# A graph network in one kernel: matrix frames ahead of row frames, part of a product between the last row frames

## The chip, the core and the metric

One NeuronCore of one Trainium2 chip. The metric is device time in microseconds (us), the median of the runs shown; lower is better. PE is TensorE, ACT ScalarE, DVE VectorE, POOL GpSimd, SP the sync engine, which here only issues DMAs.

## The reference, cut to what matters

A graph of 3125 nodes with 64 features, and 103125 edges sorted by their target `dst`. Four layers, each `x = layernorm(x + layer(x))`:

```python
x = _layernorm(x + L0(x, ...))   # sum over edges of x[src] @ weight[edge_type], 16 types
x = _layernorm(x + L1(x, ...))   # mean over edges of x[src], with x, times W.T, + b
x = _layernorm(x + L2(x, ...))   # sum over edges of edge_weight * x[src]
x = _layernorm(x + L3(x, ...))   # the same sum four times over, |differences| @ fc_w.T, prelu
```

So layer 1 is a product of x with a matrix of edge counts (3125 x 3125), layers 2 and 3 are five products with a matrix of summed edge weights.

## The kernel before, in words

**Start (0 to 78 us).** x is transposed on PE and multiplied with the 16 relation weights ("y units", `y_unit`, 26 of them); ACT and DVE copy the results out and SP stores them to the DRAM tensor `rel_rows`. The edge lists are loaded, turned by PE so that a tile of 128 edges is a column (`edges`), and DVE builds small tables: where each frame's nodes begin (`tab_q`, `tab_q2`, `tab_need`), read later by DVE and ACT with register loads (`range_of`), and a flag (`tab_flag`) that sends edge lists with too wide a spread to a general path, which is not taken here.

**Frames (78 to 1088 us).** A frame is four tiles of 128 edges; there are 806 tiles and 202 frames. Each frame has two parts.
- The *matrix part* adds the frame's edges to the two matrices. DVE builds one-hot selectors of the source (`sel_f`, L905) and keys of target and chunk (`key_b`, L908); ACT multiplies the keys with the edge weights (`key_w`, L661) and casts the selectors (L665); PE zeroes two PSUM banks with two matmuls of zeros (L1175) and multiplies selectors and keys (`frame_sums`, L1204), weights into one bank, counts into the other. DVE adds the frame's first node to the stage area (`first_node`, L877), ACT copies the rest, twice (`put_out`, L648 and L649: 950 elements each, both matrices), because the stage area is a ring of two node blocks with a pad. When a block of 125 nodes is complete (25 of them), SP stores it, ten DMAs, to `weights_t` and `counts_t` (L467).
- The *row part* is layer 0: POOL gathers 128 rows of `rel_rows` for each tile by indirect DMA (L571), DVE builds one-hot selectors of the target (`dsel`, L915), PE adds up the rows (`frame_rows`, L1214). Seven frames make a block of 28 tiles, whose sum is turned and added to the accumulator `acc` (L882 to L891, `block_turn`, L1186). POOL may run two blocks, 14 frames, ahead of PE (it waits on `rel_done`).

The loop (`step`) is a hardware loop of 14 passes with 14 frames each, and six frames after it. Matrix and row part of a frame follow each other on DVE and PE; PSUM banks 0 to 3 are used by the matrix parts in turn of two frames.

**After the frames (1088 us to the end).** First norm (`norm(0, ...)`, L1012 to L1023), x1 transposed (L1095), its own product with `wb_t` (L1267). Then the counts product: SP loads `counts_t` in 45 slices (9 groups of 3 node blocks, by 5 groups of 5 chunks) into a ring of five (L499), PE multiplies each (`column_group`, L1280), ACT copies each group's sum to `y_t` (L683), PE turns it (`by_nodes`, L1291). Second norm, then five products with `weights_t` of the same form, the last layer and the last norm. SP starts to load the counts when the last block is stored and the flag is read.

## Time and profile before

| | |
|---|---|
| median of 3 runs | 1713.93 us (1710.1 to 1722.79) |
| the profiled execution | 1713.2 us, span 1711.4 us |
| PE, matmuls | 1398.8 us busy (82%) |
| PE, weight loads | 948.2 us (55%) |
| DVE | 738.6 us (43%) |
| ACT | 861.7 us (50%) |
| POOL | 775.5 us (45%) |
| mean granted clock of PE | 0.894 |
| DMA | 307.41 MB, mean 180 GB/s |

### The profile page before, as it was taken

The page shows a single profiled execution, that of the slowest core. Times are in us where ns is not written, and L with a number is a line of the kernel's source. Part 1 is how long each engine was busy: PE and PEld are TensorE (multiplying, and loading weights), DVE is VectorE, ACT ScalarE, POOL GpSimd, SP SyncE. Part 2 cuts the span into 40 slices and gives each one's busy share as a digit, 9 for nine tenths or more (in the row PEclk, how much of TensorE's full clock was granted, in tenths as well). Part 3 has the DMA queues.
Part 4 walks back from the last instruction along what each step waited for, and adds up shares of the span by engine and source line. Part 5 has one row for each costly group of instructions (what it writes and reads, how often), then busy time and mean ns, then how long its engine had stood idle before and what let it go on. Part 6 is the DMA issues. An engine that isn't in the chain of part 4 may idle for free.

```text
span 1711.4 us, 28809 instructions
## 1 busy us (share of the span) xinstructions
PE 1398.8 (82%) x7998; PEld 948.2 (55%) x7999; DVE 738.6 (43%) x2909; ACT 861.7 (50%) x1568; POOL 775.5 (45%) x830
## 2 busy tenths in 40 slices
PE   6597968887868889696888878679699799999994
PEld 2275646665647667574666656523335355545464
DVE  3675657765747665574665757300200200000024
ACT  4386868876868777795887969400000100000002
POOL 1477777777777777777777777000000000000000
PEclk9697989989889887896988989689899899999996
DMA  8427759877676666675688759789997778788840
GB/s 241 154 44 108 110 81 127 129 110 109 97 107 101 103 102 101 103 117 87 102 122 115 110 89 133 97 360 421 394 419 304 284 289 337 288 337 313 331 190 19
DMA packets 236033, 307.41 MB, mean 180 GB/s; under 512 B 189606, under 2 KB 192890, under 8 KB 235866
## 3 DMA queue, kind: packets, MB, share of 16 engines
q1 hardware_dynamic: 207170, 278.54, 62.9%
q0 software_dynamic: 25792, 26.46, 9.0%
q10 hardware_dynamic: 2904, 0.94, 0.3%
q14 instruction: 154, 1.26, 0.3%
q8 instruction: 13, 0.21, 0.0%
HBM read 211.95 MB, written 93.91 MB: 179 GB/s over the span
## 4 chain that ended last, share of the span: by engine, by line
PE 33%; DVE 17%; DMA 16%; issue 12%; ACT 7%; DVEq 7%; SPq 3%; ACTq 3%; POOL 2%
PE ps L1280 17%; PE ps L1204 10%; DMA body<-weights_t 7%; DVEq L415 6%; DVE body L905 5%; DMA body<-counts_t 4%; DVE body L908 4%; ACT body L661 3%; DVE body L915 3%; ACTq L415 2%; SPq L467 2%; POOL body L571 2%; DMA body<-rel_rows,body 2%; ACT body L649 2%; PE ps L1291 2%
## 5 line engine op out<-in xcount | busy, mean ns | idle before, releaser
L571 POOL DMA_INDIRECT body<-rel_rows,body x806 | 769.5, 955 | 245.9 <-issue 241.0
L1204 PE MATMUL ps<-body 128*128 128x175 f32 (+5 forms) x2418 | 518.1, 370 | 171.5 <-ACT body L661 171.4
L1204 PEld LDWEIGHTS ps<-body 128*128 128x128 f32 (+1 forms) x2418 | 390.9, 177 | 333.4 <-ACT body L661 251.7
L1280 PE MATMUL ps<-body 128*64 128x375 f32 (+1 forms) x2700 | 455.3, 464 | 53.0 <-DVE body L1023 23.5
L661 ACT ACTIVATE body<-body 128x175 f32<-128x175 bf16 (+3 forms) x808 | 328.0, 478 | 215.1 <-DVE body L908 195.0
L1280 PEld LDWEIGHTS ps<-body 128*64 128x64 f32 x2700 | 213.0, 136 | 291.3 <-issue 172.9
L905 DVE TENSOR_SCALAR body<-body 128x128 f32<-128x128 f32 x808 | 184.1, 306 | 231.5 <-issue 224.2
L683 ACT COPY y_t<-ps 128x375 f32<-128x375 f32 (+2 forms) x54 | 24.2, 449 | 487.4 <-PE ps L1280 487.4
L908 DVE TENSOR_SCALAR body<-body 128x175 bf16<-128x175 f32 (+3 forms) x808 | 236.8, 354 | 0.0
L1214 PE MATMUL ps<-body 128*128 128x65 f32 x1612 | 217.4, 281 | 15.7 <-DMA body<-rel_rows,body 15.7
L1214 PEld LDWEIGHTS ps<-body 128*128 128x128 f32 x1612 | 212.6, 204 | 21.0 <-issue 15.6
L648 ACT COPY body<-ps 128x950 f32 x203 | 197.3, 972 | 20.5 <-DVE body L877 18.5
L649 ACT COPY body<-ps 128x950 f32 x203 | 197.1, 971 | 0.0
L915 DVE TENSOR_SCALAR body<-body 128x128 f32<-128x128 f32 x808 | 179.9, 300 | 0.0
L1065 DVE COPY body<-ps 128x1024 f32<-128x1024 f32 x4 | 4.9, 1224 | 309.1 <-PE ps L1280 309.1
L1175 PE MATMUL ps<-body 1*128 1x500 bf16 x407 | 124.6, 387 | 7.5 <-DVEq L865 7.5
L665 ACT CAST body<-body 128x512 bf16<-128x512 f32 x202 | 122.0, 604 | 0.0
L877 DVE TENSOR_TENSOR body<-body,ps 128x50 f32 x203 | 49.4, 243 | 150.2 <-PE ps L1204 136.9
L1042 DVE TENSOR_TENSOR x<-ps,rdeg 128x1600 f32<-128x1600 f32 x1 | 1.8, 1825 | 106.3 <-PE ps L1291 106.3
L1048 DVE TENSOR_TENSOR x<-ps,body 128x1600 f32<-128x1600 f32 x1 | 1.8, 1825 | 91.0 <-PE ps L1291 91.0
L1175 PEld LDWEIGHTS ps<-body 1*128 1x128 bf16 x407 | 22.6, 94 | 22.6 <-issue 8.3
L1115 PE MATMUL ps<-rel_sb,body 64*128 64x512 f32 x100 | 28.2, 676 | 6.7 <-DVE body L760 6.5
(166 smaller groups left out, 434.1 us busy)
## 6 DMA issues: line engine op xcount, KB each, us to landing
body<-weights_t SPq DMA_DIRECT2D x140, 937.5 KB, 8.5
weights_t<-body SPq DMA_DIRECT2D x120, 312.5 KB
counts_t<-body SPq DMA_DIRECT2D x120, 312.5 KB
body<-counts_t SPq DMA_DIRECT2D x40, 937.5 KB, 9.1
body<-rel_rows,body POOLq DMA_INDIRECT x806
rel_rows<-body SPq DMA_DIRECT2D x12, 1024.0 KB, 8.0
body<-weights_t_last SPq DMA_DIRECT2D x25, 312.5 KB, 4.8
weights_t_last<-body SPq DMA_DIRECT2D x5, 312.5 KB
```

The lines of the kernel that those rows point to most:

```text
L415: return eng.value_load(table[0:1, bass.ds(n, 1)], min_val=least, max_val=most)
L571: pool.indirect_dma_start(out=gathered[:, b % 2, G * k + s, 0:F], out_offset=None, in_=y_dram[:, :], in_offset=bass.IndirectOffsetOnAxis(a ...
L648: act.copy(stage[:, :, :, bass.ds(q + 1, FW - 1)], frame)
L649: act.copy(stage[:, :, :, bass.ds(q2 + 1, FW - 1)], frame).then_inc(evicted, 1)
L661: last = act.activation(key_w[:, b, KO[s]:KO[s] + KW[s]], key_b[:, b, KO[s]:KO[s] + KW[s]], ACT.Copy, scale=e_stage[:, half, G * k + s, 2:3])
L905: last = v.tensor_scalar(sel_f[:, b, s, :], iota_f[:, 0:P], e_stage[:, half, G * k + s, 0:1], None, ALU.is_equal)
L908: last = v.tensor_scalar(key_b[:, b, KO[s]:KO[s] + KW[s]], iota_f[:, CH * SUB[s][0]:CH * SUB[s][1]], e_stage[:, half, G * k + s, 1:2], Non ...
L915: last = v.tensor_scalar(dsel[:, b, s, :], iota_f[:, 0:P], e_stage[:, half, G * k + s, 3:4], None, ALU.is_equal)
L1175: return pe.matmul(ps[:, bank, 0:width], zero_row[0:1, 0:P], zero_row[0:1, 0:width], start=True, stop=False, skip_group_check=True)
L1204: last = pe.matmul(ps[:, 2 * b + m, CH * SUB[s][0]:CH * SUB[s][1]], sel[:, b, s, :], key[:, b, KO[s]:KO[s] + KW[s]], start=False, stop=(s ...
L1214: last = pe.matmul(ps[:, 6 + half, 0:D1], dsel[:, b, s, :], gathered[:, half, G * k + s, :], start=(k == 0 and s == 0), stop=(last_one and ...
L1280: last = pe.matmul(o, x[:, c, :], m[:, 0:blocks, ci, :], start=(c < 2), stop=(c >= CH - 2))
```

## The change

- A pass of the hardware loop has 16 matrix parts and 14 row parts (eight and seven in each half, the first matrix part of a half without a row part), 12 passes; then ten matrix parts with seven row parts. The matrices are then complete, and 27 row parts (blocks 25 to 28) remain.
- After two of these, the first norm is taken of the first 20 chunks of nodes (`FIRST_C`), whose sums are complete if block 25 begins at node 2500 or later (a new condition in the flag); x1 of these chunks is transposed and multiplied with `wb_t` between row parts; then 36 of the 45 slices of the counts product (the first four groups of chunks for all nine groups of nodes) are spread between the last 23 row parts. ACT copies the partial sums to `y_t`. After the last row part, the norm of the last five chunks, nine slices, which DVE adds to `y_t`, and `by_nodes`.
- x1t now lies where the stage area was, so ACT waits for the last store (`stage_free`) before it copies to it. SP's order of slices is `FIRST_ORDER`.
- The zeroing matmuls of `frame_sums` go: the first tile's matmul has start=True. (The three ahead of the loop stay.)
- ACT's second copy carries the weights alone (475 elements); DVE copies the counts' part in `first_node`.
- The three tables become one packed word (`tab_frame`), which `frame_values` loads and unpacks into place, pad place and block; DVE does so between L905 and L908.
- At the start: the dst load moves from ACT's queue to SP's, the type load from SP's to ACT's, 12 small weight loads from SP's to POOL's; edge transposes and bounds go between earlier y units; DVE copies four y units instead of seven.
- In the general path, POOL's last gathers come behind it.

```diff
+SF = 8
+ST = SF * G
+LOOPS = 12
+SUMS = 2 * SF * LOOPS
+ROWS = 2 * KF * LOOPS
+AHEAD = [0, 1, 1, 0, 1, 1, 0, 1, 1, 1]
+MID = NB - 4
+assert len(AHEAD) == NF - SUMS and sum(AHEAD) == KF and ROWS == KF * (MID - 1)
+
+
+FIRST_C = 20
...
+        def frame_values(eng, f):
+
+            packed = eng.value_load(tab_frame[0:1, bass.ds(f, 1)], min_val=512 * 32, max_val=512 * 32 * CH + 512 * 32 * 2)
+            return (nc.s_assert_within(eng.snap(packed % 512), FW, FW + RING - 1, skip_runtime_bounds_check_because="the table holds places in the ring"),
+                    nc.s_assert_within(eng.snap((packed // 512) % 32), 0, FW, skip_runtime_bounds_check_because="the table holds places in the pad"),
+                    eng.snap(packed // (512 * 32)))
...
-            sp.wait_ge(own_put, 1)
+            sp.wait_ge(own_put, 2)
...
+            for n, (g, cg) in enumerate(FIRST_ORDER):
+                sp.wait_ge(slice_used, n + 1)
+                if g == GROUPS - 1:
+                    sp.dma_start(ring[:, n % CG, 0:LASTB * SL], counts_t[1][cg]).then_inc(landed[n % CG], 16)
+                else:
+                    sp.dma_start(ring[:, n % CG, :], counts_t[0][g, cg]).then_inc(landed[n % CG], 16)
...
-                act.copy(stage[:, :, :, bass.ds(q2 + 1, FW - 1)], frame).then_inc(evicted, 1)
-
-            def frame_tables(f):
-                return range_of(act, tab_q, f + 1, FW + RING - 1), range_of(act, tab_q2, f + 1, FW)
-
-            def step(i, half, frames):
-                for k in range(frames):
-                    f = KF * i + k
-                    b = (KF * half + k) % 2
-                    q, q2 = frame_tables(f - 1)
-                    act.wait_ge(key_ready, f + 1)
-                    for s in range(G):
-                        last = act.activation(key_w[:, b, KO[s]:KO[s] + KW[s]], key_b[:, b, KO[s]:KO[s] + KW[s]], ACT.Copy,
-                                              scale=e_stage[:, half, G * k + s, 2:3])
-                    last.then_inc(keyw_ready, 1)
-                    act.wait_ge(self_ready, f + 1)
-                    act.copy(sel_b[:, b, :, :], sel_f[:, b, :, :]).then_inc(sel_ready, 1)
-                    if k == 3 and frames == KF:
-                        act.wait_ge(dsel_ready, KF * i + 1)
+                act.copy(stage[:, 0, :, bass.ds(q2 + 1, FW - 1)], frame[:, 0, :, :]).then_inc(evicted, 1)
...
+            norm(0, x1)
+            act.wait_ge(stage_free, 1)
+            for q in range(FIRST_C // 4):
+                x1_out(q)
+            for p in range(GROUPS):
+                width = LASTB * BLK if p == GROUPS - 1 else GN
+                act.wait_ge(slice_used, CG + (CG - 1) * (p + 1))
+                act.copy(y_t[:, p * GN:p * GN + width], ps[:, p % 2, 0:width]).then_inc(part_copied, 1)
+            norm(1, x1)
+            for q in range(FIRST_C // 4, -(-CH // 4)):
+                x1_out(q)
+            act.sem_inc(sum_copied, 2)
...
+            v.tensor_scalar(t_w[:, 2 * G + 3:2 * G + 4], dmin[0:1, NT * MID:NT * MID + 1], -1.0, float(PC * FIRST_C), ALU.mult, ALU.add)
...
+                v.tensor_tensor(a, a, ps[:, 2 * b:2 * b + 2, 0:CH], ALU.add)
+                v.tensor_copy(stage[:, 1, :, bass.ds(q2 + 1, FW - 1)],
+                              ps[:, 2 * b + 1, 0:FC].rearrange("p (d c) -> p c d", c=CH)[:, :, 1:FW]).then_inc(added, 1)
...
+            def frame_sums(f, b, half, s0):
+                v.wait_ge(win_done, f + 1)
+                for s in range(G):
+                    last = v.tensor_scalar(sel_f[:, b, s, :], iota_f[:, 0:P], e_stage[:, half, s0 + s, 0:1], None, ALU.is_equal)
+                last.then_inc(self_ready, 1)
+                q, q2, need = frame_values(v, f)
+                for s in range(G):
+                    last = v.tensor_scalar(key_b[:, b, KO[s]:KO[s] + KW[s]], iota_f[:, CH * SUB[s][0]:CH * SUB[s][1]],
+                                           e_stage[:, half, s0 + s, 1:2], None, ALU.is_equal)
+                last.then_inc(key_ready, 1)
+                first_node(f - 1, 1 - b, q, q2, need)
...
+            block_rows(MID, (0, 1))
+            norm(0, acc[:, 0:CH, 0:F], x1, x1).then_inc(x1_first, 1)
+            block_rows(MID, range(2, 6))
+            v.wait_ge(own_put, 1)
+            v.wait_ge(x1_first, 1)
+            for a, b, bank in ((0, 8, 2), (8, 16, 3), (16, FIRST_C, 5)):
+                own_add(a, b, ps[:, bank, 0:F * (b - a)].rearrange("p (c f) -> p c f", f=F))
+            v.wait_ge(own_added, 3)
+            v.tensor_tensor(cur[:, 0:FIRST_C, :], ln_c[:, 0:FIRST_C, :], bias.to_broadcast([P, FIRST_C, F]), ALU.add).then_inc(own_read, 1)
+            block_rows(MID, (6,))
+            for b in range(MID + 1, NB):
+                block_rows(b, range(frames_of(b)))
+            block_out(NB - 1, 0, NB, LAST_F)
+            c0 = range_of(v, tab_c0, NB, CH - 1)
+            block_add(NB - 1, c0)
+            v.wait_ge(acc_added, NB + 2)
+            v.wait_ge(own_read, 1)
+            norm(1, acc[:, 0:CH, 0:F], x1, x1).then_inc(x_ready, 1)
...
-                zero(2 * b, FC)
-                zero(2 * b + 1, FC)
...
-                                         start=False, stop=(s == tiles - 1), skip_group_check=True)
+                                         start=(s == 0), stop=(s == tiles - 1), skip_group_check=True)
...
+            with pe.Fori(0, LOOPS) as it:
+                for j in range(2 * SF):
+                    half, k = j // SF, j % SF - 1
+                    frame_sums(2 * SF * it + j, j % 2, G)
+                    if k >= 0:
+                        i = 2 * it + half
+                        if k == 2:
+                            block_turn(i - 1)
+                        frame_rows(i, half, k, KF * i + k, (KF * half + k) % 2, 16 * G * it + 16 * G, G, k == KF - 1)
...
+            def slice_sums(n):
+                g, cg = FIRST_ORDER[n]
+                blocks = LASTB if g == GROUPS - 1 else GB
+                pe.wait_ge(landed[n % CG], 16 * (n // CG) + 16)
+                m = ring[:, n % CG, :].rearrange("p (b c d) -> p b c d", b=GB, d=BLK) if blocks == GB else \
+                    ring[:, n % CG, 0:LASTB * SL].rearrange("p (b c d) -> p b c d", b=LASTB, d=BLK)
+                ends = (0, FIRST_C) if cg < CG - 1 else (FIRST_C, CH)
+                for ci in range(CI):
+                    c = cg * CI + ci
+                    o = ps[F * (c % 2):F * (c % 2) + F, g % 2, 0:blocks * BLK].rearrange("p (b d) -> p b d", d=BLK)
+                    last = pe.matmul(o, x1[:, c, :], m[:, :, ci, :], start=(c < ends[0] + 2), stop=(c >= ends[1] - 2))
+                last.then_inc(slice_used, 1)
+            rest = [(b, k) for b in range(MID, NB) for k in range(frames_of(b))]
+            for b, k in rest[0:2]:
+                rows_of(b, k)
+            pe.wait_ge(x1_first, 1)
+            for q in range(FIRST_C // 4):
+                x1_turned(q)
+            for b, k in rest[2:4]:
+                rows_of(b, k)
+            pe.wait_ge(x1t_copied, FIRST_C // 4)
+            own(0, FIRST_C, lambda c: ps[:, (2, 3, 5)[c // 8], F * (c % 8):F * (c % 8) + F])
             pe.wait_ge(y_end_set, 1)
+            early = (CG - 1) * GROUPS
+            for i, (b, k) in enumerate(rest[4:]):
+                for n in range(early * i // len(rest[4:]), early * (i + 1) // len(rest[4:])):
+                    if n % (CG - 1) == 0 and n >= 2 * (CG - 1):
+                        pe.wait_ge(part_copied, n // (CG - 1) - 1)
+                    slice_sums(n)
+                rows_of(b, k)
+            block_turn(NB - 1)
...
+            pe.wait_ge(x_ready, 1)
+            for q in range(FIRST_C // 4, -(-CH // 4)):
+                x1_turned(q)
+            pe.wait_ge(part_copied, GROUPS)
+            for n in range(early, len(FIRST_ORDER)):
+                p = n - early
+                pe.wait_ge(sum_copied, p + 1)
+                if p == 2:
+                    pe.wait_ge(x1t_copied, -(-CH // 4))
+                    own(FIRST_C, CH, lambda c: ps[:, 7, F * (c - FIRST_C):F * (c - FIRST_C) + F])
+                if p == GROUPS - 1:
+                    pe.wait_ge(own_read, 1)
+                    by_nodes(0, wa2_t[:, :], 0, FIRST)
+                slice_sums(n)
...
+            pool.dma_start(l1_rows[:, 0, :], l1_w[:, 0:F]).then_inc(w_loaded, 16)
...
-            load_edges(sp, type_in, typ_i, typ_loaded, 2)
+            load_edges(sp, dst_in, dst_i, dst_loaded, 3)
```

## Rows read from the trace of the kernel before

**Rows 1.** The page's groups: line, engine, names, count | busy us, mean ns | idle before it.
```profile
L571 POOL DMA_INDIRECT body<-rel_rows,body x806 | 769.5, 955 | 245.9 <-issue 241.0
...
L1214 PE MATMUL ps<-body 128*128 128x65 f32 x1612 | 217.4, 281 | 15.7 <-DMA body<-rel_rows,body 15.7
...
L649 ACT COPY body<-ps 128x950 f32 x203 | 197.1, 971 | 0.0
...
L1175 PE MATMUL ps<-body 1*128 1x500 bf16 x407 | 124.6, 387 | 7.5 <-DVEq L865 7.5
```

**Rows 2.** Busy us of each engine in two stretches, then PE clock, DMA share, GB/s.
```profile
80.00:1087.00 1007.00, 820.93 (x4551) 639.69 (x4551) 627.30 (x2740) 784.15 (x1443) 753.66 (x792) 0.88 0.69 103
450.00:480.00 30.00, 26.88 (x166) 20.87 (x165) 22.50 (x99) 26.77 (x50) 22.69 (x25) 0.99 0.90 129
```

**Rows 3.** Timeline of an ordinary frame: start us, us, what, [idle before it].
```profile
600.35 1.27 DVE L908 TENSOR_SCALAR body<-body 128x175 bf16<-128x175 f32 x4
...
601.61 0.25 DVE L877 TENSOR_TENSOR body<-body,ps 128x50 f32 x1
601.65 1.62 ACT L661 ACTIVATE body<-body 128x175 f32<-128x175 bf16 x4 [0.25 <-DVE body L908]
601.77 1.03 DVE L915 TENSOR_SCALAR body<-body 128x128 f32<-128x128 f32 x4
...
603.21 0.89 DVE L905 TENSOR_SCALAR body<-body 128x128 f32<-128x128 f32 x4 [0.42 <-issue]
...
603.33 2.24 PE L1204 MATMUL ps<-body 128*128 128x175 f32 x12 [0.53 <-ACT body L661]
...
604.02 1.34 DVE L908 TENSOR_SCALAR body<-body 128x175 bf16<-128x175 f32 x4
...
605.42 1.61 ACT L661 ACTIVATE body<-body 128x175 f32<-128x175 bf16 x4
...
607.09 2.24 PE L1204 MATMUL ps<-body 128*128 128x175 f32 x12 [0.16 <-ACT body L661]
```

**Rows 4.** Timeline at the start of the loop's second pass.
```profile
148.08 0.97 DVE L905 TENSOR_SCALAR body<-body 128x128 f32<-128x128 f32 x4 [10.52 <-issue]
...
151.83 4.22 PE L1204 MATMUL ps<-body 128*128 128x175 f32 x12 [4.42 <-ACT body L661]
```

**Rows 5.** Timeline from the last frame to the step after the counts product.
```profile
1079.89 0.88 DVE L905 TENSOR_SCALAR body<-body 128x128 f32<-128x128 f32 x4 [0.38 <-issue]
...
1087.29 0.98 ACT L649 COPY body<-ps 128x950 f32 x1
...
1098.20 5.34 PE L1095 MATMUL ps<-ident,body 128*64 128x128 f32 x25 [10.85 <-DVE body L1023]
...
1103.98 9.40 PE L1267 MATMUL ps<-wb_t,body 64*128 64x64 f32 x50 [0.44 <-ACT body L703]
...
1117.21 86.13 SPq L499 DMA_DIRECT2D body<-counts_t  x40
1121.80 8.94 PE L1280 MATMUL ps<-body 128*64 128x375 f32 x40 [8.42 <-DMA body<-counts_t]
...
1223.58 1.82 DVE L1042 TENSOR_TENSOR x<-ps,rdeg 128x1600 f32<-128x1600 f32 x1 [106.28 <-PE ps L1291]
```

**Rows 6.** The page's groups: two copies out of PSUM.
```profile
L683 ACT COPY y_t<-ps 128x375 f32<-128x375 f32 (+2 forms) x54 | 24.2, 449 | 487.4 <-PE ps L1280 487.4
...
L1065 DVE COPY body<-ps 128x1024 f32<-128x1024 f32 x4 | 4.9, 1224 | 309.1 <-PE ps L1280 309.1
```

**Rows 7.** Timeline of the start: SP's small loads, its first store, the first frame.
```profile
17.13 0.58 SPq L441 DMA_DIRECT2D body<-l_w  x1
...
23.98 28.53 SPq L456 DMA_DIRECT2D rel_rows<-body  x13
...
78.46 1.02 DVE L905 TENSOR_SCALAR body<-body 128x128 f32<-128x128 f32 x4 [2.28 <-issue]
```

**Rows 8.** Groups by line: the matmuls that turn the counts product's sums.
```profile
L1291 PE MATMUL ps<-wa_t,y_t 128*128 128x64 f32 x50 | 6.0, 277 | 0.4 <-ACT y_t L683 0.4
```

More of the change, by code:

```diff
@@ L564, in _, with gather @@
             pool.memset(gathered[:, :, :, F:D1], 1.0).then_inc(ones_set, 1)
-            for b in range(NB):
+            def gather(b):
                 for k in range(frames_of(b)):
@@ L573, in _ @@
                             in_offset=bass.IndirectOffsetOnAxis(ap=e_gid[:, t:t + 1], axis=0)).then_inc(rows_landed[b % 2][k], 16)
-            pool.sem_inc(pool_through, 1)
+            for b in range(MID):
+                gather(b)
             pool.wait_ge(flag_ready, 1)
@@ L596, in _ @@
                 pool.sem_inc(pool_passed, 1)
+            for b in range(MID, NB):
+                gather(b)
         @block.scalar
@@ L677, in _ @@
+            for j in range(NF - SUMS):
+                f = SUMS + j
+                q, q2 = frame_sums(f, f % 2, j // SF, G * (j % SF))
+                if j == 3:
+                    at = ST * (2 * LOOPS + 1)
+                    act.copy(e_stage[:, 1, 0:G * NF - at, :], e_all[:, at:G * NF, 0:3]).then_inc(staged, 1)
+                put_out(f - 1, 1 - f % 2, q, q2)
+            q, q2, _ = frame_values(act, NF)
             put_out(NF - 1, (NF - 1) % 2, q, q2)
-            act.wait_ge(x_through, 1)
@@ L1083, in _ @@
             link(v.tensor_tensor(ln_h[:, :, :], fc_sum[:, :, :], fc_neg[:, :, :], ALU.add))
[L1084 removed]
+            norm(4, ln_h[:, :, :], fc_sum, result).then_inc(out_ready, 1)
         @block.tensor
         def _(pe):
[L1089 to L1096 removed]
             pe.wait_ge(ident_made, 1)
@@ new lines, in x1_turned, with own @@
+            def x1_turned(q):
+                if q >= 2:
+                    pe.wait_ge(x1t_copied, q - 1)
+                for c in range(4 * q, min(4 * q + 4, CH)):
+                    last = pe.transpose(ps[0:F, 2 + q % 2, P * (c % 4):P * (c % 4) + P], x1[:, c, :], ident[:, :])
+                last.then_inc(x1t_put, 1)
+            def own(a, b, place):
+                for c in range(a, b):
+                    last = pe.matmul(place(c), x1t[:, c * P:c * P + P], wb_t[:, :], start=True, stop=True)
+                last.then_inc(own_put, 1)
```

394 lines of the change are left out of this document (219 added, 175 removed).

## The prediction

> **What bounds the kernel now.** I read the page's table of groups first, then the stage's windows, the timeline of one ordinary frame, the stalls, and the stretch from the last frame to the second norm. In the first view four engines are near their limit at once. POOL's 806 gathers took 769.5 busy and 245.9 idle us, of the idle only 4.9 because of PE [rows 1]: 1.26 us each, back to back, 1015 us in all, 70.5 us for a pass of 14 frames. The stage itself is 1007 us long [rows 2]: 4.99 us for each of 202 frames. DVE, ACT and PE work through it as a chain that is as slow as POOL: PE waited 15.7 us for gathered rows [rows 1], so without POOL a pass would take about 69 us.
>
> In an ordinary frame the chain is faster. From one use to the next DVE takes 3.67 us (L908 at 600.35 and 604.02), ACT 3.77 (L661 at 601.65 and 605.42), PE 3.76 (L1204 at 603.33 and 607.09) [rows 3]. Each has 0 to 0.4 us to spare and they hold each other up; in the quiet 30 us of the second window 166 PE matmuls, 22 to a frame, are 7.5 frames, and 50 ACT instructions, 7 to a frame, 7.1 [rows 2]: 4.1 us a frame. The rest of a pass, 69 - 14 x 4.1 = 11.6 us, is stalls: DVE stands idle up to 10.5 us where the loop starts over, and behind such a stall L1204 needs 4.22 us a frame instead of 2.24 [rows 3, 4], since the clock is at half speed, 1.2 of 2.4 GHz. The stage's mean clock of 0.88 [rows 2] puts a quarter of it at half speed.
>
> After the last frame nothing overlaps: the last put_out ends at 1088.3, the last block's stores keep SP until 1117.2, the first counts slice is used at 1121.8, and the step after the counts product starts at 1223.6 [rows 5]. These 135 us are what the change puts in part beside gathers that POOL still has to do.
>
> **The change, part by part.**
>
> *Fewer instructions on PE.* 404 of the 407 zeroing matmuls go, 124.6 us busy [rows 1], 0.6 us a frame. PE then needs 2.24 + 7/8 x 1.1 (L1214, 217.4 / 202 [rows 1]) = 3.2 us per matrix frame at full clock. At half clock it needs 4.22 + 7/8 x 1.6 = 5.6 where it needed 6.8 (1.6 and 1.0 for L1214 and L1175 are estimates, scaled like L1204). With ACT and DVE at 3.7 the full-clock gain is hidden behind them; the half-clock gain is not.
>
> *ACT to DVE.* ACT's second copy shrinks from 950 to 475 elements: 950 take 0.97 us [rows 1], 375 take 0.45 [rows 6], so 475 take 0.54, and ACT comes to 3.35 a frame. DVE gets the other 475. 50 elements take 0.25 [rows 3], 1024 take 1.22 [rows 6], so 475 take 0.68, and 0.56 start to start in a stream, as L877's 0.25 is 0.16 from start to start [rows 3].
>
> *DVE's tables.* Two register loads ahead of each L905 become one behind it, with three values unpacked. From L915 to the next L905 pass 1.44 us for four instructions of 0.2 to 0.3 each [rows 3]: two loads uncover 0.5. No row has the new place. Below: the load hides behind the four L905, 0; above: load and unpacking as dear as three loads, none covered, 0.9. I take 0.45, the middle, as L905's 0.8 us covers about one of the two halves. DVE per matrix frame: 0.80 (L905) + 0.45 + 1.10 (L908) + 0.16 + 0.56 + 7/8 x 0.87 (L915) + 0.22 (the blocks' sums and register work) = 4.05. DVE becomes the slowest of the three, but with 0.7 us to spare on ACT and 0.9 on PE they hold each other up less. **A matrix frame costs 4.05, about as before.**
>
> *16 to 14.* A pass now has 16 matrix frames, 64.8 us. Of the 11.6 us of stalls I keep 10.2, since a frame at half clock costs 1.2 us less. 75.0 us a pass against POOL's 70.5: the matrix chain is the bound. POOL gains 0.9 frame a pass on its lead (some four frames, estimated from the 14 us or more that its 1015 us begin ahead of the stage) and meets its limit of 14 about when the loop ends, so the gathers are hidden and on time.
>
> *The start.* SP's first store of y goes out at 23.98, behind 12 small loads from 17.13 on [rows 7]. They move to POOL's queue ahead of its copy of x; at SP's 0.6 each they are 7 us there, hidden unless the first gather comes to wait. The type load moves from SP's queue to ACT's, the dst load the other way, so DVE's first arithmetic needs nothing that is late in SP's queue. The edge transposes and the bounds go between y units. Below: nothing; above: 12 us. I take 9 for the first frame (78.5 [rows 7] to 69.5) and 5 for the first gather, near the 7 that the loads took on SP.
>
> *The sum.* Loop: 69.5 + 12 x 75.0 = 969.5. The last of ten further frames starts 9 x 4.05 later, at 1006, and its put_out ends 8.4 later as before (1079.9 to 1088.3 [rows 5]), 1014.4. SP's way to the free stage area: 28.9 us (1088.3 to 1117.2), 1043.3. The change adds a wait for this on ACT ahead of its copies to x1t. PE hangs on it at the third group of transposes, and behind it in PE's order stand two row frames, the own product and every slice. Three groups take 2.6, two row frames 2.2, 20 of 25 chunks of the own product 7.5 (of 9.40 [rows 5]), half clock after the long wait some 3: first slice at 1058.8. The ring is full by then (4.6 us from issue to use [rows 5]). Then PE does 32 full slices at 2.24 (8.94 / 4 [rows 5]), 4 short ones at 0.8, 23 row frames at 1.1 and three turns: 103 us, end 1161.8. DMA needs 2.3 us a slice as before and a tenth to a seventh more for gathers, 87 us: hidden. The last block's sums take 2.8. The second part of the norm has a fifth of the elements: below, a fifth of 9.9 us (1088.3 to 1098.2 [rows 5]); above, all of it. I take 4.3, since its ten dependent steps remain. Then two groups of transposes 2, nine slices 18.7, own 1.9, the 50 matmuls by nodes 5.9 [rows 8]: with the norm 32.8 after 1164.6, 1197.4 against 1223.6: **26.2 us saved**. Nothing behind it changes. The profiled execution took 1713.2 us (span 1711.4), so 1687 in its terms; it lies 0.7 below the median of 1713.9, so 1688.
>
> **The clock.** With 3.8 us of PE work in 4.1 the quiet window ran at 0.99 of full clock [rows 2]; behind a stall of 10 us it was half [rows 4]. Without the zeroing PE idles a fifth to a quarter of each frame. If that put half of the stage at half clock, a pass would be 8 x 5.6 + 8 x 4.05 + 6.5 = 84 us, and the time 1688 + 9 x 12.6 = 1801.
> The Trainium skill, TensorE: Matmul & The Clock Gate, section "A second HAM failure mode: psum-queue depth-cycling", says that short idles of PE between groups of matmuls, with PSUM banks cycled, made its clock swing between the levels. It speaks against taking the cheap matmuls away; by it the time would be that 1801. The trace bears this out in part only: full clock prevailed though PE had idles of up to a us in most frames.
>
> **Rivals.** Each us of a pass weighs 12.6 us (12 passes and ten frames), since the tail is PE's and not POOL's.
> 1. *The chain keeps pace with POOL*, 70.5 a pass, 3.8 a frame: DVE's load is covered and slack on ACT and PE pays. For: both are relieved. Against: DVE's added copy. 1688 - 4.5 x 12.6 = 1631. Chance 0.17.
> 2. *DVE is dearer than ACT was*: load and unpacking uncover 0.9 a frame, 4.35 + stalls = 79.8 a pass, 1748. For: two loads uncover 0.5 already [rows 3]. Against: four L905 stand in front. It ends above 1714 from 77.1 us a pass on, 0.13 us a frame above mine. Chance of over 1731: 0.13.
> 3. *The clock*, 1801: chance 0.05.
> 4. *Frames or tail a little dearer*: a pass of 76 to 78, or slices held up by gathers or by the copies of their sums, up to 15 us: 1697 to 1731. Chance 0.22.
> 5. *The general path is taken*, because the condition added to the flag fails: block 25 begins with tile 700 of 806 of the sorted edges, near node 2714, and 2500 is needed. Far slower; chance 0.01.
> My own case, 1656 to 1697, has 0.42.
>
> So faster by over 1% (about what a measurement of this kernel can tell from no change) has 0.42 + 0.17 = 0.59, within 1% 0.22, slower 0.19. The range reaches from rival 1 to the edge of rival 2, 1625 to 1731.
>
> **What would show it.** The first L905 at 67 to 72 us. DVE's long idles 75 us apart. Per matrix frame, DVE busy 0.4 us more and ACT 0.4 less. The stage's clock 0.85 to 0.9. SP's first counts load near 1043, PE's last L1214 near 1162, the step after the counts product near 1197; POOL's last gather between 1070 and 1110. I am wrong if a pass takes under 72 or over 77 us, if PE waits for gathered rows in the loop, or if PE waits for slices between the last row frames.

## The result, and the profile after

The changed kernel takes **1621.2 us** (median of 4 runs, 1619.4 to 1624.1) against 1716.8 for the kernel before, run beside it (4 runs): ratio 0.9446, 95% interval 0.9405 to 0.9487. Forecast were 1688 us and a range of 1625 to 1731.
Windows of the changed kernel: the twelve passes of the loop, the quiet 30 us that [rows 2] shows of before, and the stretch with the early slices (columns as in [rows 2]).

```profile
66.00:926.00 860.00, 634.27 (x3726) 545.88 (x3727) 681.35 (x2684) 670.16 (x1390) 655.80 (x671) 0.92 0.75 112
450.00:480.00 30.00, 22.87 (x150) 19.80 (x149) 27.08 (x105) 26.46 (x57) 22.84 (x24) 1.00 0.82 122
1000.00:1110.00 110.00, 103.21 (x624) 62.07 (x624) 28.77 (x116) 7.51 (x16) 69.06 (x73) 0.90 0.91 344
```

The loop is 860 us long, 71.7 a pass of 16 matrix and 14 row frames; 12 x 75.0 = 900 were forecast. PE's clock did not fall: 0.92 over the loop where the whole stage had 0.88 before, and 1.00 in the quiet stretch although PE is busy in 22.87 of its 30 us only.

Groups of the changed kernel by line: the gathers, DVE's two kinds of selection, the row matmuls, DVE's new copy.

```profile
L604 POOL DMA_INDIRECT body<-rel_rows,body x806 | 787.8, 977 | 245.9 <-issue 239.8 <-PE ps L1340 6.1
L953 DVE TENSOR_SCALAR body<-body 128x128 f32<-128x128 f32 x808 | 181.2, 302 | 25.3 <-issue 21.9 <-PE ps L1330 2.8 <-DVE body L918 0.7
L957 DVE TENSOR_SCALAR body<-body 128x175 bf16<-128x175 f32 (+3 forms) x808 | 238.3, 355 | 0.7 <-issue 0.5
L1340 PE MATMUL ps<-body 128*128 128x65 f32 x1612 | 224.7, 286 | 58.2 <-DMA body<-rel_rows,body 54.9 <-DVE body L965 2.7
L933 DVE COPY body<-ps 128x475 f32 x203 | 131.8, 649 | 0.1
```

POOL's two columns make 787.8 + 245.9 = 1033.7 us, 1.28 for each of the 806 gathers and 71.8 for the 56 of a pass: the length of a pass. PE's wait for gathered rows rose from 15.7 [rows 1] to 54.9 us, while POOL waited only 6.1 for PE. L953 is the L905 of before, L957 the L908: the packed register load stands between them, and L957 has 0.7 us of idle in the whole kernel.

Timeline of the changed kernel, an ordinary frame.

```profile
602.95 0.88 DVE L953 TENSOR_SCALAR body<-body 128x128 f32<-128x128 f32 x4
603.75 1.34 DVE L957 TENSOR_SCALAR body<-body 128x175 bf16<-128x175 f32 x4
605.56 0.25 DVE L932 TENSOR_TENSOR body<-body,ps 128x50 f32 x1 [0.46 <-PE ps L1330]
605.80 0.65 DVE L933 COPY body<-ps 128x475 f32 x1
606.37 0.87 DVE L953 TENSOR_SCALAR body<-body 128x128 f32<-128x128 f32 x4
```

From L953 to L957 pass 0.80 us, as without a load, and no idle stands ahead of L953 (0.42 us before L905 in [rows 3]). The added copy holds DVE for 0.57 us from start to start (0.56 was estimated).

Timeline of the changed kernel, from the stores after the last frame to the step after the counts product.

```profile
972.22 4.76 SPq L487 DMA_DIRECT2D weights_t_last<-body  x5
...
1002.16 2.81 SPq L527 DMA_DIRECT2D body<-counts_t  x5
...
1002.67 2.80 PE L1403 MATMUL ps<-ident,body 128*64 128x128 f32 x12 [18.68 <-ACT body L748]
...
1014.41 2.14 PE L1421 MATMUL ps<-body 128*64 128x375 f32 x6
...
1090.01 0.99 POOL L604 DMA_INDIRECT body<-rel_rows,body  x1 [0.30 <-issue]
...
1104.64 0.66 PE L1340 MATMUL ps<-body 128*128 128x65 f32 x4
...
1137.81 1.82 DVE L1164 TENSOR_TENSOR x<-ps,rdeg 128x1600 f32<-128x1600 f32 x1 [2.41 <-PE ps L1465]
```

L1164 starts at 1137.8; forecast was 1197.4, and before it was 1223.6 [rows 5]. The forecast and the run differ there by 59.6 us: the start 3.5 (first L953 at 66.0, not 69.5), the loop 39.1, SP's way to the first load -1.2, from there to the first slice 3.2, slices and row frames 12.1 (90.9 us from 1014.4 to 1105.3, where 103 were summed), and the rest 2.9. From L1164 to the end pass 484.6 us, where it was 487.8 before. So two thirds of the miss lie in the loop, and the question is what was wrong with 75.0 us a pass.

### The profile page after: what moved, and what is told of

It is laid out like the page before. It is cut to its first block, busy times and chain, and to the rows that moved or that the text cites. A ratio compares the mean times of both kernels' runs of the same rounds, so it can differ in the third digit from the quotient of the medians.

```text
span 1622.4 us, 27166 instructions
## 1 busy us (share of the span) xinstructions
PE 1267.0 (78%) x7594; PEld 914.9 (56%) x7595; DVE 856.9 (53%) x3124; ACT 786.7 (48%) x1595; POOL 800.0 (49%) x842
## 4 chain that ended last, share of the span: by engine, by line
PE 39%; POOL 18%; DMA 14%; issue 10%; DVE 9%; ACT 4%; SPq 2%; DVEq 1%; ACTq 1%; POOLq 0%
POOL body L604 18%; PE ps L1454 18%; PE ps L1330 7%; DMA body<-rel_rows,body 7%; DMA body<-weights_t 5%; PE ps L1421 5%; PE ps L1340 3%; ACT body L699 2%; DVE body L957 2%; PE ps L1465 2%; DVE body L953 2%; SPq L487 2%; DVE body L965 1%; PE ps L1521 1%; PE ps L1228 1%
## 5 line engine op out<-in xcount | busy, mean ns | idle before, releaser
L604 POOL DMA_INDIRECT body<-rel_rows,body x806 | 787.8, 977 | 245.9 <-issue 239.8
L1330 PE MATMUL ps<-body 128*128 128x175 f32 (+5 forms) x2418 | 493.3, 359 | 188.3 <-ACT body L699 170.9
L1330 PEld LDWEIGHTS ps<-body 128*128 128x128 f32 (+1 forms) x2418 | 382.6, 174 | 267.1 <-issue 215.7
L1454 PE MATMUL ps<-body 128*64 128x375 f32 (+1 forms) x2250 | 365.3, 463 | 33.9 <-DVE body L1105 23.5
L1340 PE MATMUL ps<-body 128*128 128x65 f32 x1612 | 224.7, 286 | 58.2 <-DMA body<-rel_rows,body 54.9
L957 DVE TENSOR_SCALAR body<-body 128x175 bf16<-128x175 f32 (+3 forms) x808 | 238.3, 355 | 0.7 <-issue 0.5
L692 ACT COPY body<-ps 128x950 f32 x203 | 197.4, 972 | 65.1 <-DVE body L933 64.7
L730 ACT COPY y_t<-ps 128x375 f32<-128x375 f32 (+1 forms) x45 | 20.2, 449 | 368.9 <-PE ps L1454 368.9
L953 DVE TENSOR_SCALAR body<-body 128x128 f32<-128x128 f32 x808 | 181.2, 302 | 25.3 <-issue 21.9
L933 DVE COPY body<-ps 128x475 f32 x203 | 131.8, 649 | 0.1
L693 ACT COPY body<-ps 128x475 f32 x203 | 113.8, 561 | 0.0
L1421 PE MATMUL ps<-body 128*64 128x375 f32 (+1 forms) x450 | 84.9, 485 | 0.2 <-issue 0.2
L757 ACT COPY y_t<-ps 128x375 f32<-128x375 f32 (+1 forms) x9 | 4.0, 449 | 94.9 <-PE ps L1421 94.9
```

The source lines that it names most:

```text
L604: pool.indirect_dma_start(out=gathered[:, b % 2, G * k + s, 0:F], out_offset=None, in_=y_dram[:, :], in_offset=bass.IndirectOffsetOnAxis(a ...
L692: act.copy(stage[:, :, :, bass.ds(q + 1, FW - 1)], frame)
L933: v.tensor_copy(stage[:, 1, :, bass.ds(q2 + 1, FW - 1)], ps[:, 2 * b + 1, 0:FC].rearrange("p (d c) -> p c d", c=CH)[:, :, 1:FW]).then_inc( ...
L953: last = v.tensor_scalar(sel_f[:, b, s, :], iota_f[:, 0:P], e_stage[:, half, s0 + s, 0:1], None, ALU.is_equal)
L957: last = v.tensor_scalar(key_b[:, b, KO[s]:KO[s] + KW[s]], iota_f[:, CH * SUB[s][0]:CH * SUB[s][1]], e_stage[:, half, s0 + s, 1:2], None, ...
L1330: last = pe.matmul(ps[:, 2 * b + m, CH * SUB[s][0]:CH * SUB[s][1]], sel[:, b, s, :], key[:, b, KO[s]:KO[s] + KW[s]], start=(s == 0), stop= ...
```

## The experiments

The theory after the first look: the engines' chain was freed of its register loads and now outruns POOL, so that the loop goes at the gathers' pace. The rivals: the zeroing matmuls' removal or ACT's lighter copy freed it; the new order of the row frames did; the chain merely keeps step. "A frame" below is the mean from the first matrix frame to the last, (last - first L953 or L905) / 201; for the changed kernel it is 4.46 us, for the one before 4.98, and "a pass" is 16 or 14 times that. The "idle ahead" is that before the frame's first selection, mean of the frames other than the first of a loop's iteration. The runs stand on several chips, and the kernel before, run beside each, took 1715.9 to 1723.9 us; so a few us between two runs say nothing, and the ratios to before are the safer numbers.

**How fast is each chain by itself?** Every second gather is left out, and PE reads each gathered tile twice.

```
-                    for s in range(tiles_of(b, k)):
+                    for s in range(0, tiles_of(b, k), 2):
...
-                    last = pe.matmul(ps[:, 6 + half, 0:D1], dsel[:, b, s, :], gathered[:, half, G * k + s, :],
+                    last = pe.matmul(ps[:, 6 + half, 0:D1], dsel[:, b, s, :], gathered[:, half, G * k + s // 2 * 2, :],
```

> The changed kernel with every second gather left out (the row matmuls read each gathered tile twice; half of the gathered rows are left out of the result), so that POOL needs some 36 us a pass in place of 71.8. Theory 1, the loop runs at POOL's pace and the chain of the other three engines is faster: PE's 54.9 us of waiting for gathered rows go, a pass falls from 71.7 to 66 to 69 us, the loop from 860 to 790 to 828, and the time to 1560 to 1592. Theory 2, the chain itself needs 71 to 72 us a pass and POOL only keeps step: pass 71 or more, time within 1% of 1621.

> The kernel before with every second gather left out in the same way. Theory 1, its chain is as slow as POOL by itself (what the prediction read: 69 us a pass of 14 frames, stalls of 11.6 us among them): pass 68 to 70 in place of 72, time 1670 to 1700. Theory 2, the stalls where the loop starts over come from the gathers' traffic and go with it: pass 58 to 63, time 1560 to 1620.

Measured: changed kernel 1595.6 us (ratio to before 0.9303, interval 0.9280 to 0.9325), 4.32 us a frame, 69.2 a pass, PE's wait for rows gone. Kernel before 1710.0 (0.9963, 0.9929 to 0.9998), 4.95 us a frame, 69.3 a pass of 14; the pass is that of theory 1, the time is 10 us above its range. So the reading of before was right (69 us a pass by itself), and the traffic of the gathers is not its stalls. The changed chain does 16 matrix frames in the time of 14, 0.63 us less for each, and is 2.6 us a pass faster than POOL's 71.8. The 1595.6 lie 3.6 above the upper end of theory 1, whose pass came out at 69.2: the mechanism holds, and its gain is smaller than given.

**What of the change made it faster?** Three edits, each on the changed kernel as it is and with half of the gathers.

```
                 pe.wait_ge(added, f + 1)
+                zero(2 * b, FC)
+                zero(2 * b + 1, FC)
                 pe.wait_ge(keyw_ready, f + 1)
...
-                                         start=(s == 0), stop=(s == tiles - 1), skip_group_check=True)
+                                         start=False, stop=(s == tiles - 1), skip_group_check=True)
```

> The changed kernel with the two zeroing matmuls a frame put back. Theory 1, PE has the room: its 668 us of 860 become 785, and the pass goes from 71.7 to 72 to 74 us, time 1625 to 1650. Theory 2, it is PE's relief that made the chain faster than predicted: 0.6 us a frame come back in full, 9.6 us a pass, 81 us a pass, time about 1740. Theory 3, the short idles of PE cost clock, and the zeroing matmuls raise it above the 0.92 of the stage: time at or under 1621.

> Half of the gathers left out as before, so that the chain runs by itself (4.32 us a matrix frame there), and the zeroing matmuls put back. Theory 1, their removal is what made the chain faster than the predicted 4.69: they come back with most of their 0.6 us, 4.75 to 4.95 a frame, time 1680 to 1725. Theory 2, they stand beside the others' work except behind stalls: 4.35 to 4.5 a frame, time 1600 to 1632.

Measured with all gathers 1634.9 us (0.9528, 0.9503 to 0.9553), 4.53 us a frame, 72.5 a pass: theory 1, 14 us dearer. By itself 1594.6 (0.9278), 4.36 a frame against 4.32: hidden, and 5 us under the range given for that. The zeroing is not what made the chain faster. Its return did not raise the clock either (0.906 over the kernel, 0.913 without it), so theory 3 falls.

```
+                q, q2, need = frame_values(v, f)
                 v.wait_ge(win_done, f + 1)
                 for s in range(G):
                     last = v.tensor_scalar(sel_f[:, b, s, :], ...
                 last.then_inc(self_ready, 1)
-                q, q2, need = frame_values(v, f)
```

> The changed kernel with DVE's one packed register load and its unpacking moved back ahead of the four selections (L953). Theory 1, the place of the load is what the predicted 0.45 us a frame was about, and it is hidden only behind the selections: 0.3 to 0.5 us a frame more on DVE, 5 to 8 us a pass, of which POOL's pace hides what slack the chain has: pass 73 to 77, time 1640 to 1690. Theory 2, the load is cheap wherever it stands: pass 71 to 72, time within 0.5% of 1621.

> Half of the gathers left out, and DVE's packed load and unpacking ahead of the selections. Theory 1, DVE sets the chain and the load's place is worth the predicted 0.45 us a frame: 4.7 to 4.85, time 1675 to 1705. Theory 2, half of it is taken up by slack on DVE: 4.4 to 4.55, time 1612 to 1645. Theory 3, nothing: 4.3 to 4.36, time 1590 to 1603.

Measured 1632.9 (0.9518, 0.9489 to 0.9548), pass 72.1: between the two theories' ranges, some 0.7% above the changed kernel. By itself 1588.0 (0.9226), 4.37 us a frame, idle ahead 0.06 us: by itself one packed load costs nothing that can be told in the old place either (theory 3 of that run, 2 us under its range), so the place is not what made the chain faster. With all gathers the place is not quite free: PE then waits 0.8 us for rows in the whole kernel where the changed kernel has 54.9, so there the chain and not POOL sets the pass. Why it is slower there than by itself is not shown.

```
-                act.copy(stage[:, 0, :, bass.ds(q2 + 1, FW - 1)], frame[:, 0, :, :]).then_inc(evicted, 1)
+                act.copy(stage[:, :, :, bass.ds(q2 + 1, FW - 1)], frame).then_inc(evicted, 1)
...
-                v.tensor_copy(stage[:, 1, :, bass.ds(q2 + 1, FW - 1)], ...
```

> Half of the gathers left out, and ACT doing the whole second copy again (0.43 us a frame back on ACT, 0.56 off DVE). Theory 1, ACT was the slowest of the chain and its relief is what paid: 4.5 to 4.8 a frame, time 1630 to 1690. Theory 2, DVE is the slowest now and is relieved: 4.0 to 4.25 a frame, time 1530 to 1580. Theory 3, the two hold the balance: within 0.06 us of 4.32.

> The changed kernel with ACT doing the whole second copy again, all gathers in. With half of the gathers this edit took 29 us off (1566.7 against 1595.6). Theory 1, POOL sets the loop at 71.8 us a pass: no gain but in stalls, 1605 to 1622, and PE waits longer for gathered rows than the 54.9 us of the changed kernel. Theory 2, the chain and POOL share the stalls, and a faster chain shortens the loop even so: 1585 to 1604.

Measured by itself 1566.7 (0.9101, 0.9068 to 0.9134), 4.21 us a frame: DVE is the slower of the two now, and the split of the copy costs the chain 29 us (35 by the ratios). With all gathers the same edit is worth nothing that can be told: 1617.0 (0.9419, 0.9384 to 0.9453) against 0.9446. That is POOL's pace: POOL's last gather stays at 1091.1 (1090.0), and PE waits 75.4 us for rows instead of 54.9.

**The number of loads.** Three register loads of three tables on DVE and two on ACT take the place of the packed one, with half of the gathers: ahead of the selections, and behind them.

```
-            packed = eng.value_load(tab_frame[0:1, bass.ds(f, 1)], ...
-            return (... packed % 512 ..., ... (packed // 512) % 32 ..., eng.snap(packed // (512 * 32)))
+            return (range_of(eng, tab_q, f, FW + RING - 1), range_of(eng, tab_q2, f, FW),
+                    range_of(eng, tab_need, f, CH + 2, 1) if eng is nc.vector else None)
```

> Half of the gathers left out (1595.6 us, 4.32 us a matrix frame). DVE loads the three values of a frame by three register loads ahead of the selections instead of one packed load, ACT its two by two. Theory 1, the number of the loads is the cost: the first selection of a frame had 0.76 us of idle before it in the kernel before (two loads) and none with one packed load in this place; three cost 0.8 to 1.2 us a frame, so 4.9 to 5.3 us a frame, time 1710 to 1790. Theory 2, it is the order of the row frames (seven in eight, one frame behind) that frees DVE: within 2% of 1596.

> The same with the three loads behind the selections, where the packed load of the changed kernel is. Theory 1a, the four selections cover them as a stream of earlier instructions: DVE's first L957 of a frame starts as it did, time within 1% of 1596. Theory 1b, the selections cover 0.8 us at most and each load takes 0.5 or more: 0.4 to 0.8 us a frame are seen at the first L957, time 1670 to 1750. Theory 2, nothing changes by loads at all: within 0.5% of 1596 here and in the run with the loads ahead.

Measured: ahead 1774.6 us (1.0323, 1.0235 to 1.0411), 5.23 us a frame; behind 1736.6 (1.0131, 1.0082 to 1.0180), 4.97 a frame. Against 1595.6 that is 179 and 141 us, 0.91 and 0.64 us a frame. Groups by line of the kernel with the three loads behind:

```profile
L957 DVE TENSOR_SCALAR body<-body 128x175 bf16<-128x175 f32 (+3 forms) x808 | 228.1, 345 | 126.8 <-issue 125.6
```

and of the one with the three ahead:

```profile
L954 DVE TENSOR_SCALAR body<-body 128x128 f32<-128x128 f32 x808 | 180.2, 295 | 216.0 <-issue 164.7 <-PE ps L1330 50.4
```

The idle, "issue" by name, stands wherever the loads stand: 125.6 us at the line behind them, where the changed kernel has 0.5. Behind the selections theory 1b came true, 0.57 us a frame at L957. The kernel before had 224.2 us of this at L905: idle ahead 0.76 us a frame, 6.6 where the loop starts over.

```profile
L905 DVE TENSOR_SCALAR body<-body 128x128 f32<-128x128 f32 x808 | 184.1, 306 | 231.5 <-issue 224.2 <-PE ps L1204 6.3
```

With ACT alone loading its two places unpacked:

```
-                q, q2, _ = frame_values(act, f)
+                q, q2 = range_of(act, tab_q, f, FW + RING - 1), range_of(act, tab_q2, f, FW)
```

> Half of the gathers left out, DVE with its one packed load, ACT alone with two loads a frame (its two places) in place of the packed one. In thin_loads_behind both engines had unpacked loads: 141 us dearer, with 0.57 us more idle at DVE's first L957 of a frame and 0.5 more at ACT's first L699. Theory 1, DVE's loads are the cost and ACT's idle follows from DVE: 1590 to 1610. Theory 2, ACT's second load costs by itself: 1625 to 1690.

Measured 1578.3 (0.9199, 0.9175 to 0.9224), 4.27 us a frame. The cost is DVE's. That it is 17 us faster than the packed load on ACT neither theory had; that unpacking costs ACT more than a second load is a guess that no run separates.

**Packing alone, on the kernel before,** one load a frame on DVE, behind the selections, and one on ACT, with half of the gathers and with all; and DVE's two old loads moved behind L905, unpacked.

```
-                    q = range_of(v, tab_q, f, FW + RING - 1)
-                    need = range_of(v, tab_need, f, CH + 2, 1)
...
                     last.then_inc(self_ready, 1)
+                    q, _, need = frame_values(v, f)
```

> The kernel before with half of the gathers left out (1710 us, 4.95 us a frame) and only the packing put in: one register load a frame on DVE, behind the selections, and one on ACT. Theory 1, the second register load was what stood between its frames, on DVE (0.82 us of idle a frame, 7.3 where the loop starts over) and on ACT: 4.25 to 4.5 us a frame, time 1570 to 1620. Theory 2, the new order of the row frames made the changed kernel's chain faster: 4.8 to 4.95 a frame, time 1680 to 1710.

> The kernel before with all its gathers and only the packing put in. Theory 1, POOL's 806 gathers at 1.26 to 1.28 us from 60 us on set the end of the stage whatever the chain does: last gather at 1074 to 1093, time 1700 to 1725. Theory 2, the gathers are slow because they wait for the chain: with a faster chain they shorten too, last gather before 1060, time 1650 to 1690.

> The kernel before with its two register loads a frame on DVE moved behind the four selections, unpacked. Theory 1a, they are covered there: DVE gets back up to 0.76 us a frame, and since POOL's pace (70.5 us a pass) is close, the time falls by POOL's slack alone: 1690 to 1712. Theory 1b, they are not covered: the idle moves to the first L908 of the frame, time within 0.5% of 1717.

Measured with half of the gathers 1595.2 us (0.9277, 0.9258 to 0.9297), 4.43 us a frame: packing alone takes 115 us off this chain. With all gathers 1728.0 (1.0066, 1.0044 to 1.0088), 3 us above the range of theory 1: nothing is gained. The two loads behind L905, all gathers in: 1723.2 (1.0033, 1.0008 to 1.0058), theory 1b by its time; in its trace the 224.2 us of "issue" at the first selections became 54.4 there, nearly all where the loop starts over, and 68.8 at L908. In an ordinary frame 0.76 became 0.32, so that the loads were half covered, and the freed chain then met POOL: PE waits 52.8 us for rows. Groups by line of the packed kernel with all gathers:

```profile
L578 POOL DMA_INDIRECT body<-rel_rows,body x806 | 785.1, 974 | 246.1 <-issue 239.7 <-PE ps L1218 6.4
...
L1218 PE MATMUL ps<-body 128*128 128x65 f32 x1612 | 232.6, 293 | 102.9 <-DMA body<-rel_rows,body 93.6 <-issue 6.8 <-DVE body L919 2.4
```

PE waits 93.6 us for rows where it waited 15.7 [rows 1], and POOL does its gathers back to back, the last at 1088.9. In it a matrix frame may not pass a row frame, so a faster chain only waits. That it is even dearer than before shows in POOL's column: the gathers take 785.1 us where they took 769.5, and the last one starts 15.1 us later (1073.8 before). Most still take 0.95 us, but 31 take over 1.15 us; in the kernel before 2 do, in the changed kernel 49. What stretches them is not shown.

**And the change without packing:** the edit of the three loads behind the selections, with all gathers.

> The changed kernel with all its gathers, and three register loads on DVE (behind the selections) and two on ACT in place of the packed one. Theory 1, the chain is then the bound at the 4.97 us a matrix frame it took with half of the gathers, and running the matrix frames ahead makes the kernel slower than before: 1730 to 1755. Theory 2, the loads are hidden behind POOL's pace when all gathers are in: 1630 to 1680.

Measured 1711.1 us (0.9962, 0.9931 to 0.9994), 4.90 us a frame. By neither range: the chain is the bound as theory 1 says, but it is a little faster than with half of the gathers, and the time is that of before and not above it. All the rest of the change, overlap included, gives 0.4% without packing.

**What the overlap is worth.** The 36 early slices stand behind the last row frames.

```
-            for i, (b, k) in enumerate(rest[4:]):
-                for n in range(early * i // len(rest[4:]), early * (i + 1) // len(rest[4:])):
...
+            for b, k in rest[4:]:
+                rows_of(b, k)
+            for n in range(early):
```

> The changed kernel with its 36 early slices of the counts product not between the last 23 row frames but behind them, all else as it is. From the first slice (1014.4) to the end of the last (1105.3) they stand interleaved for 90.9 us. Theory 1, the overlap hides the gathers' pace: the row frames alone then last until POOL's last gather has landed, near 1095, and the slices start there with three loaded: 36 at 1.9 to 2.2 are 68 to 80 us, the counts product ends 60 to 70 us later, time 1681 to 1695. Theory 2, faster gathers make up for some of it, since the slices' loads no longer run beside them: last gather near 1075, time 1655 to 1675.

Measured 1688.0 (0.9809, 0.9775 to 0.9842), theory 1: 66.8 us dearer. Last gather at 1096.7 against 1090.0, so faster gathers make up for nothing. Row matmuls by line:

```profile
L1340 PE MATMUL ps<-body 128*128 128x65 f32 x1612 | 242.7, 302 | 98.0 <-DMA body<-rel_rows,body 84.1 <-DVE body L965 7.3 <-issue 6.1
```

The wait for rows grows by 29 us (54.9 to 84.1), all of it behind the loop: time that the slices fill in the changed kernel. The clock has a part in it too. Window of this run over the row frames behind the loop (columns as in [rows 2]):

```profile
1016.00:1100.00 84.00, 47.53 (x208) 45.15 (x207) 23.73 (x98) 0.00 (x0) 62.10 (x65) 0.50 0.17 38
```

With PE idle some 3 us before most of the row frames its granted clock was 0.50 throughout, and a row frame took 1.94 us. In the changed kernel, with slices between them, the clock was 0.98 (1020 to 1100 us) and a row frame took 1.10.

**A try to do better:** ACT's whole copy and its two loads, and four row frames instead of two ahead of the own product.

```
-            for b, k in rest[2:4]:
+            for b, k in rest[2:6]:
```

> The changed kernel with three edits: ACT does the whole second copy, ACT loads its two places unpacked (each made the chain faster with half of the gathers: 28.9 and 17.3 us), and PE does four row frames instead of two between the x1 transposes and the own product, in the 18.7 us for which it waits there. Theory 1, POOL's last gather (1090) sets the end of the counts product: the stretch from the first slice gets two row frames (2.2 us) shorter and nothing else moves, 1612 to 1620. Theory 2, the chain's slack shortens the loop too: 1590 to 1612.

Measured 1640.3 (0.9514, 0.9479 to 0.9549): under neither theory, and dearer than the changed kernel. Its last gather is at 1091.2, but DVE's idle where the loop starts over is 6.8 us in the mean (2.2 in the changed kernel) and the last L953 comes at 975.0 instead of 963.5. PE waits only 14.7 us for rows (75.4 with the copy alone), so the lost time is the chain's and not POOL's. Why the three edits together lose what two of them gain with half of the gathers is not settled. The changed kernel stands.

## Why the prediction was right and wrong

- **What bounds the kernel** was right: POOL and the chain at one pace, 69 us a pass without POOL (69.3 measured).
- **The stalls** are the step that failed: "Of the 11.6 us of stalls I keep 10.2". With half of the gathers, where the chain runs by itself:

| | pass, us | frames in it | ordinary frame | rest of the pass | DVE idle where the loop starts over | PE clock |
|---|---|---|---|---|---|---|
| forecast for the change | 75.0 | 16 | 4.05 | 10.2 | | |
| changed kernel | 69.7 | 16 | 3.89 | 7.5 | 3.9 | 0.93 |
| with the zeroing | 70.3 | 16 | 3.97 | 6.8 | 3.6 | 0.92 |
| with ACT's whole copy | 67.9 | 16 | 3.80 | 7.1 | 4.7 | 0.95 |
| with three loads behind | 80.0 | 16 | 4.70 | 4.8 | 1.6 | 0.83 |
| kernel before | 69.9 | 14 | 4.20 | 11.1 | 7.3 | 0.88 |
| before, with packing alone | 62.8 | 14 | 3.77 | 10.0 | 6.2 | 0.92 |

A pass is taken here from the start of one iteration to that of the next, an ordinary frame is the median of the frames other than the first of an iteration, and the rest is what the pass has above that many ordinary frames. So the stalls of the kernel before were read rightly (11.6, measured 11.1); what was wrong is that 10.2 of them stay. They are 7.5, and the frames are 0.16 us shorter than summed: together 5.3 us a pass, half from each. For the 1.4 us by which the stalls were to shrink the prediction gives no sum, only half-clock frames that cost 1.2 us less.
- **What shortened them.** The loads are the frame's part: packing alone, on DVE and ACT, takes 0.43 us off an ordinary frame of the kernel before (4.20 to 3.77), and the prediction gave DVE's loads 0.05 (0.5 to 0.45). But it leaves 10.0 us of stalls, 6.2 of them DVE's idle where the loop starts over. These shrink only with the changed loop. Neither the zeroing (6.8) nor ACT's copy (7.1) is the reason; with three loads they are no larger (4.8), though a longer frame can hide a part of them. The new order of the row frames is what is left, and no run tries it alone.
- **The register load behind L905**, 0.45 us between bounds of 0 and 0.9: by itself it is 0. The lower bound was the row to take.
- **The sum of a frame**, 4.05, came near 3.89 although its load was priced at 0.45: with the load at 0 the sum is 3.60, and DVE waits instead (0.46 us for PE in the frame above).
- **Rival 1** (0.17) happened: the chain outran POOL, a pass came to 71.7 (70.5 there, since a gather takes 1.28 us in the mean instead of 1.26). Its 1631 lacks the tail's terms. Rival 2's 4.35 a frame does not follow from its own 0.9 (4.05 - 0.45 + 0.9 = 4.50); it did not happen.
- **"DVE becomes the slowest of the three"** was right; 29 us by itself, and hidden behind POOL.
- **Slices and row frames**, 103 us, took 90.9. The full slice was priced at 2.24 us by a row of the kernel before, 8.94 us for four [rows 5], half of which ran at 1.2 GHz: the granted clock was 0.74 from 1121 to 1131 us. The slices behind it, at a clock of 1.00, took 2.11 each. A window of the kernel before, then two slices in a row of the changed kernel:

```profile
1121.00:1131.00 10.00, 9.04 (x42) 4.01 (x44) 0.00 (x0) 0.00 (x0) 0.00 (x0) 0.74 1.02 425
...
1029.13 3.38 PE L1421 MATMUL ps<-body 128*64 128x375 f32 x20
```

A slice alone takes 2.11 us in the changed kernel too, two in a row take 3.38, 1.69 each. In the trace the matmuls of two chunks, which write different halves of PSUM's partitions, start within 0.01 us of each other; a slice has five chunks, so that the fifth starts alone unless another slice follows. That PE would be the bound there, and that PE would not wait for slices, held.
- **The clock** (0.05) did not cost the 113 us priced: 0.92 in the loop, 1.00 in the quiet stretch with PE idle in a quarter of it. It did swing: 28 stretches at 1.2 GHz, 141 of the loop's 861 us (33 and 232 of 959 us before). The Trainium skill, TensorE: Matmul & The Clock Gate, section "A second HAM failure mode: psum-queue depth-cycling", tells of a kernel whose clock swung between the two levels because PE idled often and briefly between its groups of matmuls. This trace shows the swings and not that the cheap matmuls hold them off: with them back, and half of the gathers, 140 us ran at 1.2 GHz, without them 117. Where PE's idles grew, as with three loads, the clock did fall (0.83).
- **The start**: 12.5 us for the first frame where 9 were taken (the upper bound was 12), 2.0 for the first gather where 5 were (59.9 to 57.9). With the loop at POOL's pace only the second counts.
- **SP's way** (30.1 for 28.9), the last frame's way out (8.6 for 8.4) and ACT's new wait for the stage area (PE hangs on it for 18.7 us) came as written; the first slice was 12.3 us behind the first load and not 15.5.
- Of the signs named beforehand the last gather at 1070 to 1110 held (1090.0), and ACT's 0.4 us less a frame (861.7 to 786.7 us in all). The first L953 came at 66.0 (67 to 72), the clock was 0.92 (0.85 to 0.9), the first counts load came at 1002.2 (1043), the last row frame at 1105.3 (1162) and the step after the counts product at 1137.8 (1197). "I am wrong if a pass takes under 72" and "if PE waits for gathered rows in the loop" both came true.

**Where the 95.6 us come from.** Packing alone: no gain (0.7% dearer), because POOL sets the pace when row and matrix frames go in step. Everything but packing: 0.4%, because the chain sets it. Everything but the overlap of the slices: 1.9%. All together: 5.5%. The packing makes a chain that can run ahead of POOL, 16 to 14 lets it do so, and the slices fill the time in which POOL finishes. The first and the last of these are shown by runs; that it is 16 to 14, and not another part of the change, rests on those that were taken back one by one (zeroing 14 us, the load's place 12, ACT's copy nothing).

## What to carry to other kernels

Where two resources go at the same pace, run each by itself (halve the other's work) before pricing a change: it shows which edits can matter and that two edits, each worth nothing, may be worth 5% together. Sum the idle named "issue" ahead of each line over the whole kernel, and split the sum into ordinary frames and those that start the loop over: here the first part went with the register loads (0.76 us a frame) and the second stayed (7.3 us, and 6.2 with packing alone, both with half of the gathers). Before you price a group from a row, read the granted clock of that stretch and whether the change will put another such group right behind it.

## What the runs showed of the hardware

- With half of the gathers, one register load a frame on DVE with its unpacking costs nothing seen, ahead of a stream of four instructions or behind it (with all gathers, 0.7% ahead of it). Three cost 0.64 us a frame behind it and 0.91 ahead.
- Unpacking three values out of one loaded word by division and remainder did not show on DVE (0.7 us of idle at L957 in all).
- POOL's gathers start 1.249 to 1.252 us apart (median) in the loop of both kernels and of the packed kernel before, and in the changed kernel beside the slices' loads at 344 GB/s. The mean is another matter: 1.257 us in the kernel before, 1.279 with packing alone, 1.282 in the changed kernel (from 100 to 900 us), by single gathers that take up to 1.9 us.
- PE's clock was 0.50 over 84 us in which it idled some 3 us before most row frames, and 0.98 over the same work with slices between: 1.94 us a row frame against 1.10.
